# Moving the last wait of the attention loop and splitting the final norms of a two-layer sandwich kernel

## The edit

Two places are touched.

In the drain, the output projection goes to banks 0 and 1 in place of 2 and 3, and PE waits for `biased` at 62 in place of 64, which is after round 1 of pair 7 in place of round 2. To go with it, `hidden_bank` swaps its two bank pairs for the early batches. On DVE the last bias round and the two reciprocals run before slot `B` of step 7, in place of after slot `C`.

In the final norms, the eight root instructions leave `scaled` and become a piece `roots` of their own, and `FINISH_AT` is written anew: fewer pieces after `gate(0, 5)`, the pieces spread over more gates. No instruction is added or taken away but for waits.

```
-        WO_BANK = 2
+        WO_BANK = 0
...
-            return RING_BANKS[0] if (i[1], f) == (0, 1) else 2 * (f % 2)
+            return RING_BANKS[0] if (i[1], f) == (0, 1) else 2 * ((f + (i[1] < EARLY)) % 2)
...
-        FINISH_AT = {(0, 5): [("sums", 0), ("scaled", 0), ("sums", 1)],
-                     (1, 0): [("scaled", 1)], (1, 1): [("sums", EARLY)], (1, 2): [("scaled", EARLY)],
-                     (1, 3): [("sums", 2)], (1, 4): [("scaled", 2)],
-                     (1, 5): [("sums", 3), ("scaled", 3), ("sums", 4), ("scaled", 4)],
-                     (2, 0): [("sums", EARLY + 1)], (2, 2): [("scaled", EARLY + 1)]}
+        FINISH_AT = {(0, 5): [("sums", 0), ("roots", 0)], (1, 0): [("scaled", 0), ("sums", 1)],
+                     (1, 1): [("roots", 1), ("scaled", 1)], (1, 2): [("sums", EARLY)],
+                     (1, 3): [("roots", EARLY), ("scaled", EARLY)], (1, 4): [("sums", 2)],
+                     (1, 5): [("roots", 2), ("scaled", 2), ("sums", 3), ("roots", 3), ("scaled", 3)],
+                     (2, 0): [("sums", 4)], (2, 1): [("roots", 4), ("scaled", 4)], (2, 2): [("sums", EARLY + 1)],
+                     (2, 3): [("roots", EARLY + 1), ("scaled", EARLY + 1)]}
...
+            def last_pair():
+
+                bias_round(last, HP - 1, 2)
+                for n in (H - 2, H - 1):
+                    reciprocals(last, n)
...
                 for part in VECTOR_STEP:
+                    if part == "B" and a[0] is None and a[1] == B - 1 and g == HP - 1:
+                        last_pair()
...
                 step(last, g, (None, B - 2), None)
-            bias_round(last, HP - 1, 2)
-            for n in (H - 2, H - 1):
-                reciprocals(last, n)
...
             def scaled(b, tiles=(0, T)):
...
-                rsqrt(f_did, f_in_order, vare_p, rstd_p, newton_p, tiles)
...
+            def roots(tiles=(0, T)):
+                rsqrt(f_did, f_in_order, vare_p, rstd_p, newton_p, tiles)
+
             def scaled_last(tiles):
+                roots(tiles)
                 scaled(B - 1, tiles)
...
                 pe.wait_ge(ring_ready, ring_count(a, ("O", HP - 2)))
-                pe.wait_ge(biased, at(i, H * T, H * T))
+                pe.wait_ge(biased, at(i, H * T, H * T - 2))
```

More of the change, by code:

```diff
@@ L1482, in _ @@
                             sums(b)
+                        elif what == "roots":
+                            roots()
                         else:
```

## The computation

```
x = x + ln(attn0(ln(x)))   # 16 heads of 64, causal, a bias by position, softmax; out @ Wo + bo
x = x + ln(ffn0(ln(x)))    # x @ weight.T plus a pooled term
x = x + ln(attn1(ln(x)))   # linear attention: states k'v of two kinds, their product, q @ state, a norm, @ Wo + bo
x = x + ln(moe(ln(x)))     # shared expert + 64 experts, top 8, capacity 160, swiglu of width 768
```

## Baseline

| | us |
|---|---|
| three runs | 2167.77, 2169.01, 2172.38 |
| median | 2169.01 |
| the profiled execution, its own time | 2168.89 |
| its span, first to last instruction | 2166.8 |
| PE busy in it | 2102.9 |
| mean granted TensorE clock | 0.994 |

### Profiler output for the unedited kernel

One profiled execution on the slowest core, in us unless ns is written; L12 is line 12 of the kernel. 1 busy time (PEld: TensorE's weight loads), 2 busy tenths in 40 slices (PEclk: granted clock), 3 DMA queues, 4 the chain that ended last, 5 costly groups with the idle time before them and its releaser, 6 DMA issues.

```text
span 2166.8 us, 37485 instructions
## 1 busy us (share of the span) xinstructions
PE 2102.9 (97%) x11844; PEld 1550.7 (72%) x11844; DVE 975.6 (45%) x3780; ACT 828.7 (38%) x2130; POOL 842.5 (39%) x958
## 2 busy tenths in 40 slices
PE   8999999999999999999998999999999999999998
PEld 4555656566556656656565665799999999999956
DVE  3426655655565565575565534122222222222246
ACT  4746545645645555465465212111111111111110
POOL 3426526626446356266266230413232223222222
PEclk9999999999999999999999999999999999999999
DMA  9400001000000000000001300278778777888841
GB/s 319 121 0 11 11 22 64 35 30 25 25 18 21 35 16 5 31 17 6 20 22 58 139 28 35 70 264 270 257 259 272 269 260 257 268 262 270 270 109 59
DMA packets 101979, 245.43 MB, mean 113 GB/s; under 512 B 22916, under 2 KB 78435, under 8 KB 93488
## 3 DMA queue, kind: packets, MB, share of 16 engines
q1 hardware_dynamic: 75696, 223.83, 28.6%
q0 software_dynamic: 26112, 19.55, 5.5%
HBM read 193.71 MB, written 87.91 MB: 130 GB/s over the span
## 4 chain that ended last, share of the span: by engine, by line
PE 83%; DVE 7%; issue 4%; ACT 2%; POOL 2%; DMA 1%; DVEq 0%; POOLq 0%; ACTq 0%
PE bank L1951 19%; PE bank L1964 9%; PE bank L1541 9%; PE bank L1588 7%; PE bank L1854 6%; PE bank L1564 6%; PE bank L1578 5%; PE bank L1552 5%; PE bank L1866 3%; PE bank L1532 3%; POOL prob L675 2%; DVE stats L1004 2%; PE bank L1638 1%; PE bank L1616 1%; PE bank L1630 1%
## 5 line engine op out<-in xcount | busy, mean ns | idle before, releaser
L675 POOL TENSOR_TENSOR prob<-prob,rsum 128x128 f32<-128x128 f32 (+3 forms) x512 | 349.5, 715 | 541.6 <-DVE rsum L1090 541.5
L1951 PE MATMUL bank<-pT,big_w 128*128 128x160 f32 x3072 | 438.2, 299 | 0.0
L1951 PEld LDWEIGHTS bank<-pT,big_w 128*128 128x128 f32 x3072 | 422.7, 190 | 0.1
L680 POOL DMA_INDIRECT disp<-send,slot x288 | 285.4, 991 | 198.1 <-DVE slot L1284 109.5
L798 ACT ACTIVATE prob<-prob,negmax 128x512 f32<-128x512 f32 (+3 forms) x512 | 287.3, 568 | 80.6 <-DVE negmax L1081 80.1
L726 POOL DMA_INDIRECT acc<-qk,token_e x64 | 99.1, 1549 | 490.1 <-issue 171.4
L1081 DVE CUSTOM_DVE_ANT_0 prob<-bank,bias 128x512 f32<-128x512 f32 (+3 forms) x512 | 220.7, 487 | 109.7 <-PE bank L1552 100.5
L1541 PE MATMUL bank<-xT,big_w 128*128 128x512 f32 x512 | 250.9, 614 | 6.4 <-ACT v_s L781 3.5
L956 ACT ACTIVATE pT<-bank 128x480 f32<-128x480 f32 x128 | 73.1, 571 | 458.7 <-PE bank L1951 458.7
L1410 DVE TENSOR_TENSOR pT<-pT,bank 128x480 f32<-128x480 f32 x128 | 83.8, 655 | 335.9 <-PE bank L1951 335.8
L1964 PE MATMUL bank<-pT,big_w 128*128 128x160 f32 x1536 | 219.3, 299 | 0.0
(11 more groups left out here) (197 smaller groups left out, 2501.5 us busy)
## 6 DMA issues: line engine op xcount, KB each, us to landing
big_w<-ew SPq DMA_DIRECT2D x64, 1536.0 KB, 6.9
big_w<-ew SPq DMA_DIRECT2D x64, 768.0 KB, 5.9
disp<-send SPq DMA_DIRECT2D x1, 10272.0 KB, 37.4
xT<-disp SPq DMA_DIRECT2D x64, 160.5 KB, 5.4
disp<-send,slot POOLq DMA_INDIRECT x288
x<-x SPq DMA_DIRECT2D x8, 512.0 KB, 4.0
x_d<-x SPq DMA_DIRECT2D x8, 512.0 KB, 2.7
hT_d<-hT SPq DMA_DIRECT2D x8, 512.0 KB, 2.6
```

The lines of the kernel that those rows point to most:

```text
L675: i = g.tensor_tensor(pr, pr, rsum[:, n, t:t + 1].to_broadcast([P, COLS[t]]), ALU.mult)
L680: g.indirect_dma_start(out=disp, out_offset=bass.IndirectOffsetOnAxis(ap=slot[:, t, k:k + 1], axis=0), in_=send[:, t, :], in_offset=None, ...
L1951: i = mm(bank[2 * half + 1 - part][:, q * CAP:(q + 1) * CAP], w1[:, c, f * P:(f + 1) * P], xbT[:, c], start=(c == 0), stop=(c == C - 1), s ...
```

## Timing with the edit

The kernel now needs 0.5% less time.

The changed kernel took 2159.16 us in the median of five runs (2158.4 to 2159.76), the kernel before 2169.01 (2167.77 to 2173.26) beside it: a ratio of 0.995 with a 95% interval of 0.9935 to 0.9964. It is faster by 9.85 us, where 11.9 were forecast; the interval reaches from 7.8 to 14.1 us, so what separates 9.85 from 11.9 has to be read from the rows and not from the times. The profiled execution of the changed kernel took 2159.16, that of the kernel before 2168.89, so 9.7 less.

A forecast was written before the change was run, and what follows sets the result against it. PE was taken as the bound, busy 2102.9 of 2166.8 us. The drain's 9.47 and the final norms' 2.4 sum to 11.9 us, off 2168.89, so 2157.0 was forecast, range 2153 to 2161.5.

The forecast's parts named there:

- Drain on PE: Output projection after the attention loop: starts without its idle time, 9.47 us gained, 7.42 of wait and 2.05 of clock.
- What must be there when the projection ends: Drain: head 14 needed at 1189.84, ready by 1187.0; DVE and POOL excluding each other costs 0 to 0.8 us, taken as none.
- What is pushed back: Drain: `x3_norm` ends some 2.2 us later, but `moe_T` has 9 us spare; cost taken as nothing.
- The middle passes the gain on: Chain and experts: PE has no gap to win there, so a shift entering in front should come out behind.
- Final norms: Final norms on PE: 5.3 us gone less 1.5 and 1.4 coming back, net 2.4 us gained.
- The short waits: Final norms: DVE's late gates make PE wait briefly, losing 1.5 us in n = 1 and 1.4 in n = 2.
- what goes: Final norms, n = 1: the old excess of 5.3 us goes, 3.5 of late unit 2 and 1.8 of lower clock.
- The sum: Whole kernel: 9.47 + 2.4 = 11.9 us off the profiled 2168.89, giving 2157.0.
- (c): Drain rival: PE waits for head 14 as long as it waits now, 2166.5 us; chance 0.05, with no change included.
- (a): Final norms rival: they give nothing or lose, short waits growing or bringing the lower clock, 2159.4 to 2164 us; chance 0.09.
- (d): Final norms rival: many short PE waits hold the clock low for the whole stretch, 2204 us, slower than before; chance 0.03.
- (b): Final norms rival: the short waits do not arise, 2154.1 us; chance 0.07.

The follow-up runs named there:

- experiment 2: Kernel before with extra matmuls filling PE's old drain wait: 32 ran too long, ratio 1.0019 to the kernel before; with 16, ratio 0.9988, drain 32.03 us.
- banks_only: Kernel before with the new banks and the wait for 62, DVE's pieces left behind `x3_norm`: ratio 0.9953 to the kernel before, drain 25.14 us.
- experiment 3: Changed kernel with a third final-norms table, pieces cut to fit PE's unit, the rest where DVE idles: ratio 0.9934 to the kernel before, final norms 54.47 us.
- the fillers: Runs with extra matmuls in PE's waits: kernel before, drain wait (32: ratio 1.0019; 16: 0.9988); first-probabilities wait, 24 (1.0014; changed kernel 0.9943) or 12 (0.9991; 0.994).

## Review

### Why the prediction was right, and where its sizes were off

The mechanism of the drain was right and is shown by runs; that of the final norms was right in the rows, with a gain that is small against what one profile differs from the next. The time, 2159.16 for 2157.0, lies in the range.

- *Drain on PE*, 9.47: measured 9.43, with the clock's 2.05 shown as about 2.0 by experiment 2.
- *What must be there when the projection ends*: right to take nothing between 0 and 0.8, though DVE and POOL did exclude each other for about 1 us of POOL and 2 of DVE. Head 14 had time to spare. Even the old order, with POOL finishing last of all, was late by only 0.31 us (`banks_only`). The prediction took the move of the DVE pieces to be a part of the gain; it is worth 0.5 us once the banks are changed.
- *What is pushed back*, at nothing: right; `moe_T` came at 1198.92, 7 us after `x3_norm` ended.
- *The middle passes the gain on*: right, 849.8 us in both.
- *Final norms*, 2.4: 1.93 between the two profiles, and by the means of eight and three profiles 1.4. The short waits were right in place (the four brackets above) and nearly in cost: n = 1 took 32.78 us for a forecast 32.5, n = 2 24.80 for 24.65, and these two differences are what the pair of profiles is short of 2.4. The term that was badly sized is what goes. Its 5.3 us were taken from one profile as if they were the old table's price. Against 54.25 us without a wait (31.0 and 23.25), the eight profiles of the old table lost 2.25 to 6.7, in the mean 4.5, as the long wait ran from 1.16 to 3.56. And its 1.8 for the clock was about 0.8 of clock and a second wait that the clock hid, and came in five profiles of eight. That the pair of profiles came as near as 1.93 is luck of a late landing.
- *The sum*: the rest of the gap, 1.6 us, was lost in front, 1.3 of it by the clock. The forecast did not have it, since the profile of the kernel before happens to be one where the clock held there. Of the 11.9 - 9.7 between forecast and the two profiled executions, 1.6 are this and 0.5 the final norms.
- *Rivals*: (c), the wait replaced, would have shown a bracket on the transposes of head 14; there is none. (a) and (d) needed longer short waits or a lower clock behind them: they came at 0.46 to 0.62 us, and the clock was 1.00 from 2084 to 2142. The rule of the Trainium skill that stood behind (d) did not show here: in "TensorE: Matmul & The Clock Gate", section "A second HAM failure mode: psum-queue depth-cycling", frequent short pauses of PE make the clock swing, and these four did not. (b) fell, since all four waits came; that they are not needed is shown by another table, that of experiment 3.

The version that beats both kernels by the trace is the changed kernel with the table of experiment 3: 3.1 us less in the final norms than the changed kernel's. By time its interval overlaps with the changed kernel's, so the 3 us are shown by the rows and not by the times.

### What to carry to other kernels

When a late result can be met from two sides, by giving the waiting engine something else first or by bringing the result sooner, price each alone: here either brought over 8 of 9.4 us, and the second only the remainder. When one engine's side work is spread by hand beside a full engine, compare every piece with the length of one unit of the full engine, and put what doesn't fit where the side engine stands idle: moving the pieces took 3 us that a total of DVE time, unchanged, could not have shown. And a wait behind which the clock may fall has a price that changes from one execution to the next; before it goes into a sum, look at more than one profile.

### What the runs showed that I had not expected

The clock behind the same wait of 2.88 or 2.89 us fell in seven of ten profiles and held in three, at a cost of 1.2 to 1.6 us; within one execution of the kernel before it fell behind four of seven waits of 2.06 to 2.36 us, and a wait of 2.36 held where one of 2.13 did not. In the final norms it held behind the three shortest waits of the old table and fell behind the five longest. DVE instructions on four elements per partition took 0.53 to 0.96 us in place of 0.16 while POOL multiplied beside them. And one float32 matmul of the program is two matmul rows of the trace, which made three of the fillers twice as long as they were meant.
